# The row of dequantization steps: TensorE in place of a round trip through DRAM

## What was changed

The steps of a tile are multiplied into the identity matrix, which puts them on the diagonal of a 128x128 fp32 tile. A matmul of a matrix of ones with that tile gives a PSUM block in which every partition holds the 128 steps as a row. ScalarE copies four such blocks to `deq_row`. This is done for each half of 512 tokens: the first between the transposes of tile 3 and the last output-projection products of tile 7, the second behind the fifth gate and up product. `deq_dram`, its eight stores and its two loads are gone.

```diff
+    deq_dg = cv(AR6, 12288, 512, F32)
+    def pe_steps(t, h, bank):
+        for c in range(4):
+            t.wait_ge(dgq.h, dgq.at(4 * h + c))
+            mm = t.matmul(pb[bank][:, c * 128:(c + 1) * 128], ones_sq[:], deq_dg[:, c * 128:(c + 1) * 128],
+                          start=(c == 0), stop=(c == 3))
+        mm.then_inc(bcf.h, bcf.up(h))
...
         pe_xq(t, 3)
+        t.wait_ge(xqe.h, xqe.at((2, 1)))
+        pe_steps(t, 0, 1)
         pe_op_quad(t, 7, 28)
...
# pe_gate_up
+            if m == 1:
+                t.wait_ge(dqr.h, dqr.at(0))
-        if m in (4, 6):
+        if m == 4:
             t.wait_ge(xqe.h, xqe.at((7, 1)))
+        elif m == 6:
+            t.wait_ge(dqr.h, dqr.at(1))
...
# pe_ffn
-        for m in range(4, 8):
+        pe_gate_up(t, 4)
+        pe_steps(t, 1, 2)
+        for m in range(5, 8):
             pe_gate_up(t, m)
...
# dve_ln, at its end
+        v.wait_ge(ln_v.h, ln_v.at((tt, "deq")))
+        if tt == 4:
+            v.wait_ge(bcf.h, bcf.at(0))
+        v.tensor_scalar(deq_dg[:, tt % 4 * 128:(tt % 4 + 1) * 128], ident[:], col(19), None,
+                        ALU.mult).then_inc(dgq.h, dgq.up(tt))
...
# dve_gd
-        v.wait_ge(deq_ld[jg].h, deq_ld[jg].at(0))
+        v.wait_ge(dqr.h, dqr.at(jg))
...
+    def act_steps(s, h, bank):
+        s.wait_ge(bcf.h, bcf.at(h))
+        s.copy(deq_row[:, h * 512:(h + 1) * 512], pb[bank][:, :]).then_inc(dqr.h, dqr.up(h))
...
# act_outproj
         act_xq(s, 3)
+        act_steps(s, 0, 1)
...
         act_silu(s, 3)
+        act_steps(s, 1, 2)
...
# sp
         for tt in range(NTT):
-            q.wait_ge(ln_v.h, ln_v.at((tt, "deq")))
-            q.dma_start(out=deq_dram[tt // 4, tt % 4], in_=lst[:, tt * 20 + 19: tt * 20 + 20]
-                        ).then_inc(deq_st[tt // 4].h, deq_st[tt // 4].up(tt, 16))
             sp_r1(q, tt)
-            if tt % 4 == 3:
-                h = tt // 4
-                q.wait_ge(deq_st[h].h, deq_st[h].at(tt))
-                q.wait_ge(xqf.h, xqf.at((3, 1)))
-                q.dma_start(out=deq_row[:, h * 512:(h + 1) * 512],
-                            in_=deq_dram[h].rearrange("c p -> (c p)").partition_broadcast(128)
-                            ).then_inc(deq_ld[h].h, deq_ld[h].up(0, 16))
```

More of the change, by code:

```diff
@@ L92, in build_nc @@
     r1_dram = nc.dram_tensor("r1_dram", [NTT, 128, HID], F32, kind="Internal").ap()
-    deq_dram = nc.dram_tensor("deq_dram", [2, 4, 128], F32, kind="Internal").ap()
     p_dram = nc.dram_tensor("p_dram", [14, 128, 2 * T], BF16, kind="Internal").ap()
@@ L293, in build_nc @@
     r1_st = [sig(f"r1_{i}_stored") for i in range(2)]
-    deq_st, deq_ld = ([sig(f"deq{i}_{w}") for i in range(2)] for w in ("stored", "landed"))
+    dgq, bcf, dqr = sig("step_on_diagonal"), sig("steps_spread"), sig("step_row_ready")
     wg_ld = [sig(f"wg{i}_landed") for i in range(4)]
```

## The computation

```python
# one layer, hidden size 2048
x = layernorm(x + mamba2(x))                     # in-projection, conv, scan, gate, out-projection
def activation_quant(x):
    s = 127.0 / max(abs(x), axis=-1)
    return clip(round(s * x), -128, 127) / s     # a step (1/s) for each token
xq = activation_quant(rms_norm(x))               # rms_norm here subtracts the mean
g  = silu(xq @ sign(W_g).T)                      # W_g, W_u: 8192 x 2048
u  = xq @ sign(W_u).T
x  = layernorm(x + (g * u) @ sign(W_d).T)        # W_d: 2048 x 8192
```

## Baseline

| | before |
|---|---|
| median of 3 runs | 2443.23 us (2441.43 to 2448.87) |
| the profiled execution: time, span of its slowest core | 2439.15 us, 2437.4 us |
| spans of the eight cores | 2419.4 to 2437.4 us |
| TensorE matmul busy | 2283.7 us (94%) |
| VectorE, ScalarE, GpSimd busy | 63%, 47%, 18% |
| granted clock, mean | 0.980 |
| from 1104 to 1153 us | TensorE idle |
| granted clock, 1153 to 1180, 1204 to 1222 us | 0.89, 0.93 |
| last output-projection matmul ends, first product starts | 1103.4 us, 1246.7 us |

### Profiler output for the unedited kernel

The page is one execution under the profiler, slowest core; times in us unless marked ns, Lnnn a source line. Parts: engine busy times, 40 slices in busy tenths (PEclk is TensorE's granted clock), DMA queues, the critical chain, the costliest instruction groups (busy, mean ns, idle before and its releaser), DMA issues.

```text
span 2437.4 us, 36936 instructions; the slowest of 8 cores (2419.4 to 2437.4 us)
## 1 busy us (share of the span) xinstructions
PE 2283.7 (94%) x12576; PEld 1084.3 (44%) x12576; DVE 1546.2 (63%) x2204; ACT 1143.8 (47%) x1540; POOL 437.7 (18%) x461
## 2 busy tenths in 40 slices
PE   3999999999999999991599999999999999999998
PEld 1454545555555544440244444444444444444443
DVE  1656668988999843381379999999999950101104
ACT  1445458988898830022334444444444434232220
POOL 1000000000000010000034444444444421000000
PEclk9999999999999999995799999999999999999999
DMA  9734568888888797469965555555556569756557
GB/s 151 117 55 66 80 111 170 167 167 164 169 162 161 167 190 157 78 48 77 83 96 87 87 87 87 87 96 106 110 100 114 99 133 199 152 87 136 115 96 256
DMA packets 99464, 296.91 MB, mean 122 GB/s; under 512 B 12496, under 2 KB 20944, under 8 KB 97232
## 3 DMA queue, kind: packets, MB, share of 16 engines
q0 software_dynamic: 51024, 177.56, 46.0%
q1 hardware_dynamic: 48256, 117.00, 21.8%
HBM read 439.15 MB, written 32.90 MB: 194 GB/s over the span
## 4 chain that ended last, share of the span: by engine, by line
PE 74%; DVE 10%; issue 5%; ACT 5%; DMA 3%; another core or an unknown queue 3%; DVEq 0%; POOL 0%; ACTq 0%; SPq 0%; POOLq 0%
PE pb L683 27%; PE pb L713 18%; PE pb L328 17%; PE pb L579 8%; DVE AR L729 4%; DMA XT<-x_prev 1%; PE pb L448 1%; DVE AR L1078 1%; DVE AR L862 1%; ACT AR L1184 1%; PE pb L371 1%; ACT AR L1183 1%; DVE AR L1079 1%; DMA deq_dram<-lst 1%
## 5 line engine op out<-in xcount | busy, mean ns | idle before, releaser
L683 PE MATMUL pb<-AR 128*128 128x512 bf16 x3360 | 731.7, 380 | 11.0 <-DVE AR L1079 11.0
L683 PEld LDWEIGHTS pb<-AR 128*128 128x128 bf16 x3360 | 326.9, 98 | 415.8 <-issue 27.3
L328 PE MATMUL pb<-AR 128*128 128x512 bf16 x2048 | 459.0, 380 | 0.0
L729 DVE SCALAR_TENSOR_TENSOR AR<-AR,convw_sb 128x1024 f32<-128x1024 bf16 x192 | 246.6, 1284 | 105.0 <-ACT AR L1184 90.9
L1520 POOL TENSOR_TENSOR AR<-AR 128x2048 bf16<-128x2048 bf16 x60 | 244.1, 4069 | 327.0 <-ACT AR L1391 171.9
L328 PEld LDWEIGHTS pb<-AR 128*128 128x128 bf16 x2048 | 195.7, 98 | 220.9 <-issue 2.2
L1380 ACT ACTIVATE AR<-AR 128x2048 bf16<-128x2048 bf16 x64 | 121.9, 1910 | 258.7 <-DMA AR<-wd 258.7
L328 PE MATMUL pb<-XT,AR 128*128 128x512 bf16 x1024 | 228.2, 381 | 0.0
L579 PE MATMUL pb<-AR,XT 128*128 128x512 bf16 x1024 | 224.0, 381 | 0.0
L713 PE MATMUL pb<-AR,XT 128*128 128x512 bf16 x1024 | 221.8, 379 | 0.3 <-ACT AR L1380 0.3
L713 PE MATMUL pb<-AR 128*128 128x512 bf16 x1024 | 221.7, 379 | 0.0
(11 more groups left out here) (180 smaller groups left out, 2408.1 us busy)
## 6 DMA issues: line engine op xcount, KB each, us to landing
AR<-whs POOLq DMA_DIRECT2D x64, 512.0 KB, 7.4
AR<-ab_dram SPq DMA_DIRECT2D x64, 512.0 KB, 6.4
AR<-wd POOLq DMA_DIRECT2D x64, 512.0 KB, 13.0
AR<-wg POOLq DMA_DIRECT2D x63, 512.0 KB, 8.7
AR<-wu POOLq DMA_DIRECT2D x63, 512.0 KB, 8.8
AR<-wgt POOLq DMA_DIRECT2D x32, 512.0 KB, 6.3
AR<-ea_dram SPq DMA_DIRECT2D x64, 256.0 KB, 7.1
AR<-wop POOLq DMA_DIRECT2D x32, 512.0 KB, 7.4
```

The source lines that it names most:

```text
L328: mm = t.matmul(pb[bank][:, :], w[:, kc * 128:(kc + 1) * 128], x[:, kc * T + half * 512: kc * T + (half + 1) * 512], start=(kc == 0), stop ...
L683: mm = t.matmul(bank_of(s, i)[:, :], w[:, kc * 128:(kc + 1) * 128], x[:, kc * 512:(kc + 1) * 512], start=(kc == 0), stop=(kc == 7))
L729: v.scalar_tensor_tensor(u[:], h[:, k:k + T], convw[:, oc * 4 + k: oc * 4 + k + 1], u[:], ALU.mult, ALU.add).then_inc(tap.h, tap.up((key, k)))
```

## On the chip

Run time went down by 3.2%.

With the change the kernel takes 2367.25 us (three executions, 2365.12 to 2369.92), against 2444.57 us before (four, 2441.43 to 2448.87) on the same chip: a ratio of 0.9683 (95% interval 0.966 to 0.9706), 77 us less. In some executions here the cores of one half of the chip, or of both, ran at a lower granted clock and took longer: they are left out of every time, ratio and core's row given, among them one of the kernel after (2622.53 us), with which its median would be 2368.59 us.

A forecast was written before the change was run, and what follows sets the result against it. DMA, not arithmetic, was taken to bound the stretch from 1060 to 1247 us. Removing 74.5 us of waits and about 4 us of low clock, less 3 us of matmuls and about 14 us of returning waits, gave 2381 us, range 2364 to 2404.

The forecast's parts named there:

- one term of the sum: After the late weights: waits they hid would come back on sign operations, table loads and first weight sums, about 14 us.
- a wait of 38.8 us of ScalarE for a weight tile: Output projection to feed-forward, 1060 to 1247 us: this gate weight wait makes ScalarE copy the transposed tokens late.
- the small stores for what held it up: Ahead of the residual stores in their queue: eight stores of 128 four-byte pieces block stores and weight loads alike.
- the strongest rival that the prediction named: Residual stores block DMA, weights stay late and hide the 11.0 us wait, new work on path: 2447 us; slower: chance 0.02.
- The rest of that rival: Same stretch: the megabyte residual stores themselves block the DMA engines, so weight tiles stay as late; about 2447 us.
- TensorE's two long waits of 74.5 us: Between 1060 and 1247 us: 49.7 us for ScalarE's token copy and 24.8 us for VectorE's quantized tile, both to go.
- The low clock after them: After TensorE's two waits: about 4 us of low granted clock would go too.
- The new fp32 matmuls: Added on TensorE near the path: eight small matmuls, estimated at 1.5 us per half, 3 us in the sum.
- the two new ScalarE copies: Added on ScalarE near the path: two copies of 0.6 us.
- the eight new VectorE operations: Added on VectorE near the path: eight small operations of about 0.2 us each.
- the 14 us of waits that were to come back: Waits hidden by late weights: three pairs of sign operations of 1.9 us each, table loads, first weight sums; together about 14 us.

## Afterwards

### Why the prediction was right, and which term it had too large

The time fell from 2444.6 us to between 2365.1 and 2369.9 us (ratio 0.9683, 0.966 to 0.9706); forecast were 2381 us and a range of 2364 to 2404 us. The measured time lies near the lower end of that range, because one term of the sum, below, was too large.

**The main cause.** The gain comes from taking away eight tiny DMA stores, not from the way in which the row is made now. With those stores alone put back into the changed kernel, unread, it took 2428.9 to 2436.5 us, a ratio of 1.0015 to the kernel before. With them and the wait for them left out of the kernel before (its loads then read an input), nothing added anywhere, that took 2371.0 to 2372.1 us, a ratio of 0.9758. About 6 us more came with the new route on the same chip; whether from the row made on TensorE or from the load back that is spared was not separated. Each store wrote 128 pieces of four bytes, the steps of one token tile, into 512 adjacent bytes of DRAM.

**What bounds the stretch.** The prediction read the hole in TensorE's work back to a wait of 38.8 us of ScalarE for a weight tile, and took the small stores for what held it up. That was right. In the 22 us from 1082 us on, in which the late weight tiles were issued, the packets of the stores' queue took 94.7% of the DMA engines' time for 1.61 MB, and the weights' queue moved no packet; in the changed kernel, over as long a stretch, the two queues moved 2.56 and 2.09 MB. The megabyte stores of the normalized tiles (the residual stores), behind the small ones in their queue, fell from 43.4 to 4.9 us to landing.

**What of the small stores does it.** The prediction left this at their being four-byte pieces. Measured, size alone is not it: eight stores of as many four-byte pieces, each 512 bytes from the next, land in 2.7 us in the median and leave the time at 2365 us, as pieces of 512 bytes do. Adjacent ones take 27.3 us, of which a part is the wait behind the megabyte stores that they slow down: the first store, with none ahead of it, took 13.6 us (6.9 to 12.2 us on three other cores), against 1.4 us for the first with pieces 512 bytes apart. Pieces 8 bytes apart take 7.4 to 11.0 us on four cores; 64 bytes apart, 2.9 us. The Trainium skill, "DMA: Bandwidth & Descriptors", section "Specifications", says that below 512 bytes a transfer is done as a read, a modification and a write. By that alone the spaced pieces would be as slow as the adjacent ones; the runs do not bear that out, and only writes that fall close together show the cost. That such reads and writes of shared bytes wait for one another would fit, but that is a guess: which part of the chip makes them wait was not measured.

**The wait for the load back.** VectorE waited 11.0 us for it, and the strongest rival that the prediction named held that this wait lay in the shadow of the late weights. So it did: with the stores back in the changed kernel but no load back, the time was that of the kernel before. The rest of that rival, that the megabyte stores themselves block the engines, is wrong: they are all still there in the changed kernel, and land in 4.9 us.

**The sum.** TensorE's two long waits of 74.5 us went, as forecast. The low clock after them was put at 4 us; TensorE's busy time over the whole span fell by 2.8 us (2283.7 to 2280.9) although the new matmuls were added to it, which makes about 5 us. The new fp32 matmuls took 1.13 and 1.05 us, 2.2 us against the 3 us set down; the two new ScalarE copies took 0.61 and 0.59 us, as forecast, and the eight new VectorE operations 0.28 or 0.29 us each, where about 0.2 was forecast. The step that failed in size is the 14 us of waits that were to come back behind the late weights, on sign operations, table loads and the first weight sums. TensorE's waits from 1060 to 1300 us were 81.1 us before (51.4 + 24.8 + 3.9 + 1.0) and are 8.3 us now: 72.8 us less, so of the 74.5 us removed only 1.7 us came back. The sign operations fit almost wholly under TensorE's own work, as these of the changed kernel show (start us, us, engine, line, operation):

```profile
1102.49 1.92 ACT L1401 ACTIVATE AR<-AR 128x2048 bf16<-128x2048 bf16 x1
1104.30 1.91 ACT L1403 ACTIVATE AR<-AR 128x2048 bf16<-128x2048 bf16 x1
1106.11 1.92 ACT L1365 COPY AR<-pb 128x1024 bf16<-128x1024 bf16 x2
```

They run while TensorE works on the steps' matmuls and the end of the output projection, and the copy follows at once; the gate product behind it then starts after a gap of 0.73 us:

```profile
1108.17 0.38 PE L666 MATMUL pb<-AR 128*128 128x512 bf16 x1 [0.73 <-ACT AR L1365]
```

The first weight sums hold the first paired product up by 0.20 us, not by the 3.41 us of before. Had the term been 2 us in place of 14, the sum would have given 2369 us, which lies among the measured times.

**On other chips the gain was smaller.** Where the experiments ran, the kernel before took 2424.6 to 2435.6 us, and the changed kernel with spaced four-byte stores added was faster by a ratio of 0.9735, about 64 us, where the chip of the result showed 77. The changed kernel itself was not run there. With spaced stores added it took about the same on the other chips (2362.9 to 2365.8 us) as the kernel after on its own (2365.1 to 2369.9), while the kernel before differed by about 17 and 20 us. That adjacent small writes take longer on one chip, or at one moment, than on another is a guess; it was not looked into.

### What to carry to other kernels

A column of one value per partition should not be stored to adjacent words of DRAM while other transfers matter: turn the column on TensorE, which here costs 1.1 us for 512 values, with four VectorE operations of 0.29 us and a ScalarE copy of 0.6 us. Giving each piece a place 64 bytes from the next made the store harmless too; distances between 8 and 64 bytes were not tried, and no run read such spaced pieces back. When an engine waits long for a load of ordinary size, compare its time to landing with the same load elsewhere in the kernel, and look at what the other queues had in flight, however few bytes that is. When a late transfer is the cause, most of what it delayed on other engines can have slack once it comes in time, as here; do not book that work as waits that come back unless it lies on the chain at full speed.

### What the runs showed of the hardware

Half a kilobyte of adjacent four-byte writes took 27.3 us to land, in the median of eight stores, where the same pieces 512 bytes apart took 2.7 us (13.6 and 1.4 us for the first store, with nothing ahead of it in the stretch), and it delayed loads of another queue that read other memory: a pair of weight tiles took 68.9 and 83.7 us with the adjacent stores, and 8.4 and 10.4 us with the spaced ones.

The idle TensorE also lost its clock. Windows of the kernel before (us, busy time and instructions of PE, PEld, DVE, ACT and POOL, then granted clock, DMA share, GB/s):

```profile
1060.00:1104.00 44.00, 42.19 (x241) 20.55 (x239) 35.47 (x98) 17.94 (x21) 2.68 (x4) 1.00 0.85 52
1104.00:1153.00 49.00, 0.00 (x0) 0.00 (x0) 0.00 (x0) 5.71 (x5) 1.05 (x2) 0.54 1.03 74
1153.00:1180.00 27.00, 25.56 (x128) 11.69 (x128) 11.88 (x31) 12.13 (x11) 0.00 (x0) 0.89 0.98 100
```

In the 49 us without work the granted clock fell to a mean of 0.54, close to the lower of its two levels (1.2 of 2.4 GHz). The first matmuls after it started 0.42 us apart, at 1153.45, 1153.88 and 1154.30 us, and from 1158.87 us on 0.21 us apart; from 1153 to 1180 us the granted clock was 0.89 in the mean.
